# Last token tile in halves, the fold of one group between two low-rank products of the next, and the turn of x1 moved by one head set

## The chip, the cores and the metric

One core of a Trainium2 chip runs the whole program. The metric is the device time of one execution in microseconds (us). Three runs of the kernel before gave 1171.68, 1172.78 and 1173.58 us; the median is 1172.78.

## What is computed

The input x is 4 sequences of 1024 tokens with 256 features, all in f32. Cut to what matters:

```python
# attention, 16 heads of 128 in 4 head sets, windows of 64 tokens, each sees itself and the one before
q, k, v = x @ Wq, x @ Wk, x @ Wv
attn = softmax(mask(q @ k.T / sqrt(128)))
x = layernorm(x + (attn @ v) @ Wo)
# experts: 8, top 2 by x @ gate_w.T, the two weights softmaxed over the tokens of a sequence
for e in range(8):
    c = weight of expert e for each token, or 0
    h_e = silu(x @ w_up.T + 2 * (x @ up_A[e].T @ up_B[e].T)) * (x @ w_gate.T + 2 * (x @ gate_A[e].T @ gate_B[e].T))
    mixed += c * h_e
    lora_down += 2 * (c * h_e) @ down_A[e].T @ down_B[e].T
x = layernorm(x + mixed @ w_down.T + lora_down)
```

## The kernel before

**Staging.** Two phases run one after the other on the same core. The attention phase works on 16 groups of 256 tokens (`NG`); group 0, a hardware loop over groups 1 to 13 (on TensorE to 14), then the rest. The expert phase works on 8 groups of 512 tokens (`NG2`), each in 6 hidden chunks `j` (`HC`), five of 128 rows and the last of 64. Every matrix product in f32 is made of parts: an operand is split in a high part (a copy rounded by ScalarE) and a low part (the rest, subtracted by VectorE), and `product` multiplies high by high, high by low and low by high, so three matmuls stand for one. Transposes and scores are plain f32.

**Order.** There is no scheduler. Each engine has its own hand-written program, and the order of the calls is the order of execution. Engines wait for each other by counting semaphores (`wait_ge`, and `need`, which leaves out waits for zero).

**A pass of the attention loop on TensorE.** For each of four head sets `g`: `transpose_prob(i, g)`, `scores` of the next set, `project_q` of the one after that, `head_out(i, g)` (prob times v), and `project_out` of the set before, whose 24 matmuls add into one bank. In the third set (`g == 2`) the key projection `project_k(i + 1)` and `transpose_x1(i - 1)` stand between `head_out` and `project_out`; in the fourth, `project_v(i + 1)` and `gate_logits(i - 1)`. `transpose_x1` turns the normalised tile x1 of the group before (four 128x128 transposes, L712), ScalarE copies it out of the bank (`copy_x1t`, L859), SyncE stores it to DRAM for the expert phase, and the gate logits are made from it. VectorE makes the normalised tile in the second head set (`norm_apply`). On ScalarE each head set is `prob_hi` (two copies, L801), the exponents (`exps`, L815), `copy_q`, and `out_hi`; in the third set `copy_k` and `copy_x1t` follow. VectorE divides prob by its row sums (`normalise`, L998).

**A group of the expert phase.** A token has two experts. For chunk j TensorE makes `base` (up and gate products with expert 0's low-rank part), ScalarE `silu` (L1555), VectorE `gate` (L1648) and `scale` by the token's weight (L1656). Then `delta` (low-rank difference to expert 1) is added in the same banks and the same is done for expert 1; `mix` (L1665) adds both. `part_hi_of` (ScalarE, L1565) and `part_lo_of` (VectorE, L1616 through `lo_part`) split expert 0's value and the mixed one. TensorE multiplies them one chunk later: `down_low_rank` into the banks `yb[0]` and `yb[1]` (three matmuls for each expert, two in the last chunk), and `down` into the output banks `ob`, partly ahead of the delta products, partly behind. `ahead = (TT2, 0)[j] if j < 2 else HALF` says how many of four token tiles go ahead.

**The end of a group** runs in the next one. In its chunk 0 VectorE masks both low-rank sums (`mask_y`, L1682), subtracts (`sum_y`, L1686), ScalarE takes the high part (`y_hi_of`, L1575) and VectorE the low one (`y_lo_of`). In its chunk 1 TensorE does `down_low_rank` of chunk 0 and then `fold(n - 1)`: 12 matmuls that multiply the masked low-rank sums with `down_B` into `ob`. VectorE adds the residual (`add_out`, L1697), takes mean and variance (`bn_stats`, `bn_aggr`, L1703 to L1717), GpSimd raises the variance to -0.5 (`rstd_of`, L1346), VectorE applies it (`norm_apply`, L1723), and SyncE stores.

**The last group** has nothing behind it, so these steps run as one chain after the loop. On TensorE:

```python
            down_low_rank(NG2 - 1, HC - 1)
            down(NG2 - 1, HC - 1)
            fold(NG2 - 1)
```

On VectorE the two masks, the difference and the low part work on all 512 tokens; then residual and statistics are done for tokens 0 to 255 and 256 to 511 in turn, and the apply for each half.

## Time and profile before

| what | value |
|---|---|
| median of three runs | 1172.78 us |
| the profiled execution | 1172.16 us |
| its span (first to last instruction) | 1170.4 us |
| TensorE busy | 1153.6 us, 8290 matmuls |
| VectorE busy | 857.6 us |
| ScalarE busy | 623.7 us |
| GpSimd busy | 67.8 us |
| attention phase | about the first 744 us |

Times in the rows are from the span's start. A TensorE matmul in the trace is longer than the distance to the next one, since they overlap; so a run of matmuls is measured by its starts, or two equal runs are compared. A row that stands for several instructions gives the time from the first start to the last end. The time behind the last instruction, up to the span's end, is the last store.

### The profile page before, as it was taken

What the parts mean: (1) busy time and instruction counts of PE and PEld (TensorE: products, weight loads), DVE (VectorE), ACT (ScalarE), POOL (GpSimd) and SP (SyncE); (2) the same over time, 40 slices, a digit from 0 to 9 for tenths busy, and PEclk for the clock granted to TensorE, in tenths of its full rate; (3) what the DMA queues carried; (4) which work ended last, traced back from release to release, by engine and by line L of the source; (5) the groups of instructions that cost most, each with busy time, mean ns of one, the idle gap of its engine ahead of it and who ended that gap; (6) DMA issues with size and microseconds to landing.
All of it is one profiled execution on the core that took longest, in us unless ns stands there. A gap on an engine that the chain in (4) does not pass through costs nothing.

```text
span 1170.4 us, 24074 instructions
## 1 busy us (share of the span) xinstructions
PE 1153.6 (99%) x8290; PEld 1078.3 (92%) x8290; DVE 857.6 (73%) x2595; ACT 623.7 (53%) x1788; POOL 67.8 (6%) x81
## 2 busy tenths in 40 slices
PE   9999999999999999999999999999999999999995
PEld 8999999999999999999999999888888888888884
DVE  6786676676676766766766788778778787788776
ACT  7766666665656656566666668434333333333321
POOL 4000000000000000000000002300000000000000
PEclk9999999999999999999999999999999999999997
DMA  7040100101101001001001001302021120202001
GB/s 225 19 156 10 36 13 23 36 0 36 35 1 36 27 9 36 27 9 36 13 23 36 9 18 60 121 1 73 21 73 40 62 68 29 72 18 72 19 19 36
DMA packets 38480, 48.33 MB, mean 41 GB/s; under 512 B 2472, under 2 KB 27752, under 8 KB 38440
## 3 DMA queue, kind: packets, MB, share of 16 engines
q1 hardware_dynamic: 38440, 47.83, 12.7%
q8 instruction: 22, 0.36, 0.1%
q14 instruction: 18, 0.15, 0.1%
HBM read 34.15 MB, written 12.88 MB: 40 GB/s over the span
## 4 chain that ended last, share of the span: by engine, by line
PE 89%; DVE 5%; ACT 3%; issue 2%; DMA 0%; POOL 0%; DVEq 0%; POOLq 0%; SPq 0%; ACTq 0%
PE bank L97 73%; PE bank L652 9%; PE bank L670 5%; PE bank L720 1%; DVE raw L1656 1%; ACT attn_prob L815 1%; ACT wo_area L1565 1%; DVE raw L1648 1%; DVE wo_area L1616 1%; PE bank L712 1%; DVE raw L1665 1%; ACT raw L1555 1%; DVE raw L1682 0%; DMA raw<-wk 0%; DVE attn_neg_s L986 0%
## 5 line engine op out<-in xcount | busy, mean ns | idle before, releaser
L815 ACT ACTIVATE attn_prob<-attn_neg_s,attn_neg_max 128x128 f32<-128x128 f32 x512 | 198.8, 391 | 110.3 <-DVE attn_neg_max L986 110.3
L97 PE MATMUL bank<-x1t_in,split_area 128*128 128x256 f32 x1908 | 241.7, 282 | 0.9 <-DVE split_area L959 0.7
L97 PEld LDWEIGHTS bank<-x1t_in,split_area 128*128 128x128 f32 x1908 | 229.0, 188 | 1.4 <-DVE split_area L959 0.9
L97 PE MATMUL bank<-wo_area,attn_o_sb 128*128 128x256 f32 x1536 | 189.8, 280 | 0.0
L97 PEld LDWEIGHTS bank<-wo_area,attn_o_sb 128*128 128x128 f32 x1536 | 181.5, 188 | 0.2
L959 DVE TENSOR_TENSOR turned<-bank,turned 128x512 fp32r<-128x512 f32 x128 | 82.5, 686 | 100.0 <-ACT turned L801 99.8
L1565 ACT ACTIVATE wo_area<-raw 128x512 fp32r<-128x512 f32 (+1 forms) x96 | 60.7, 632 | 159.9 <-DVE raw L1665 95.7
L97 PE MATMUL bank<-wo_area,split_area 128*128 128x512 f32 x552 | 142.9, 393 | 2.1 <-DVE wo_area L1616 1.8
L801 ACT ACTIVATE turned<-bank 128x512 fp32r<-128x512 f32 x128 | 69.8, 594 | 127.6 <-PE bank L670 127.6
L652 PE MATMUL bank<-attn_kt,attn_q_sb 128*128 128x128 f32 x1024 | 124.8, 275 | 0.0
L97 PEld LDWEIGHTS bank<-wo_area,split_area 128*128 128x128 f32 x552 | 101.2, 188 | 25.0 <-DVE wo_area L1616 5.4
L652 PEld LDWEIGHTS bank<-attn_kt,attn_q_sb 128*128 128x128 f32 x1024 | 119.5, 192 | 0.1
L1555 ACT ACTIVATE raw<-bank 128x512 f32<-128x512 f32 (+1 forms) x96 | 57.3, 597 | 96.9 <-PE bank L97 96.5
L97 PE MATMUL bank<-turned,attn_v_sb 128*128 128x256 f32 x768 | 101.9, 282 | 0.0
L815 ACT ACTIVATION_READ_ACCUMULATOR attn_prob<-attn_neg_s,attn_neg_max 128x1 f32 x512 | 96.4, 188 | 0.0
L1648 DVE TENSOR_TENSOR raw<-raw,bank 128x512 f32<-128x512 f32 (+1 forms) x96 | 65.8, 685 | 41.6 <-ACT raw L1555 39.4
L97 PEld LDWEIGHTS bank<-turned,attn_v_sb 128*128 128x128 f32 x768 | 95.4, 188 | 0.0
L1616 DVE TENSOR_TENSOR wo_area<-raw,wo_area 128x512 fp32r<-128x512 f32 (+1 forms) x96 | 66.5, 692 | 38.8 <-ACT wo_area L1565 37.6
L998 DVE TENSOR_TENSOR attn_prob<-attn_prob,attn_row_inv 128x512 f32<-128x512 f32 x128 | 89.7, 700 | 4.4
L995 DVE RECIPROCAL attn_row_inv<-attn_row_sum 128x4 f32<-128x4 f32 x128 | 22.6, 177 | 93.3 <-ACT attn_prob L815 93.3
L959 DVE TENSOR_TENSOR attn_o_sb<-bank,attn_o_sb 128x512 fp32r<-128x512 f32 x128 | 82.5, 686 | 5.5 <-ACT attn_o_sb L833 2.4
L986 DVE CUSTOM_DVE_ANT_0 attn_neg_s<-bank,attn_mask 128x128 f32<-128x128 f32 x384 | 86.4, 286 | 0.0
(177 smaller groups left out, 1659.1 us busy)
## 6 DMA issues: line engine op xcount, KB each, us to landing
attn_xt_raw<-x_t SPq DMA_DIRECT2D x16, 256.0 KB, 2.6
attn_x_res<-x SPq DMA_DIRECT2D x16, 256.0 KB, 2.8
x_dram<-x_cur SPq DMA_DIRECT2D x16, 256.0 KB, 3.0
x1t_dram<-x1t_cur SPq DMA_DIRECT2D x16, 256.0 KB, 2.1
x1t_in<-x1t_dram SPq DMA_DIRECT2D x8, 512.0 KB, 6.9
ffn_x_res<-x_dram SPq DMA_DIRECT2D x8, 512.0 KB, 3.8
out<-ffn_summed SPq DMA_DIRECT2D x7, 512.0 KB, 2.9
raw<-wo SPq DMA_DIRECT2D x4, 512.0 KB, 5.1
```

The costliest lines, as they stand in the source:

```text
L97: last = eng.matmul(out, stationary(a, c), moving(b, c), start=start and m == 0, stop=stop and m == n - 1, skip_group_check=True)
L652: last = pe.matmul(sp[b][:, t * P:(t + 1) * P], q_sb[:, w, 2 * pair:2 * pair + 2, :], kt[:, g, w * WIN:w * WIN + 2 * WIN], start=True, sto ...
L670: last = pe.transpose(po[b][:, t * P:(t + 1) * P], prob[:, 4 * b + t, :], ident[:, :])
L801: act.activation(pt_sb[:, HI, 2 * b:2 * b + 2, :].rearrange("p w n -> p (w n)"), po[b][:, :], ACT.Copy).then_inc(pt_hi, 1)
L815: last = act.activation(out, src, ACT.Exp, bias=neg_max[:, n:n + 1], scale=-1.0, accum_out=row_sum[:, n:n + 1])
L959: return dve.tensor_tensor(out, src, hi.bitcast(F32), ALU.subtract)
L986: last = dve.tensor_tensor_reduce(out=neg_s[:, n, :], in0=sp[b][:, t * P:(t + 1) * P], in1=m[:, :], scale=-SCALE, scalar=BIG, op0=ALU.add, ...
L998: dve.tensor_tensor(tiles, tiles, row_inv[:, 4 * b:4 * b + 4].unsqueeze(2).to_broadcast([P, 4, P]), ALU.mult).then_inc(prob_ready, 1)
L1555: act.activation(gated[rows_of(j), k, :], sums(j)[0], ACT.Silu).then_inc(silu_done, 1)
L1565: act.activation(parts[j % 2][rows, k, HI, :], (gated, mixed_sb)[k][rows, 0, :], ACT.Copy).then_inc(part_hi, 1)
L1616: return dve.tensor_tensor(out_, src, hi.bitcast(F32), ALU.subtract)
L1648: dve.tensor_tensor(gated[rows, k, :], gated[rows, k, :], sums(j)[1], ALU.mult).then_inc(gate_done, 1)
```

## The change

There are three edits.

1. In the attention loop and group 14, `transpose_x1(i - 1)` on TensorE moves from the third head set, behind `project_k`, to the fourth, behind `transpose_prob`. `copy_x1t(i - 1)` on ScalarE moves from the end of the third set to behind `prob_hi` of the fourth. Group 15 keeps both where they were.
2. In the expert phase, chunk 1 of groups 1 to 7, `fold(n - 1)` stands between expert 0's and expert 1's part of `down_low_rank`.
3. In the last group, the last chunk's second expert, the sums behind it, and the normalisation work on halves of 256 tokens. The whole down projection of the chunk before goes behind the delta products. The normalisation of the last four tiles is shared: ScalarE does tiles 0, 1 and 3 as x * rstd + shift, with shift = -mean * rstd made by VectorE, and VectorE does tile 2.

```diff
@@ attention, TensorE and ScalarE
                     transpose_prob(i, g)
+                    if g == 3 and not first and not last:
+                        transpose_x1(i - 1)
...
-                        if not first:
+                        if last:
                             transpose_x1(i - 1)
...
+                    if g == 3 and not first and not last:
+                        copy_x1t(i - 1)
...
-                        if not first:
+                        if last:
                             copy_x1t(i - 1)
@@ expert phase
+        def part_of(h):
+
+            return (slice(0, GT2), 0) if h is None else (slice(h * GT, (h + 1) * GT), h)
@@ SyncE, the last stores
-            for half in range(2):
-                store(NG2 - 1, HALF * half, HALF * (half + 1))
+            sp_.wait_ge(norm_done, TT2 * (NG2 - 1) + HALF)
+            sp_.dma_start(out_tiles[NG2 - 1][:, 0:HALF, :], summed[:, 0:HALF, :]).then_inc(out_stored, 16)
+            sp_.wait_ge(norm_done, TT2 * (NG2 - 1) + HALF + 1)
+            sp_.wait_ge(last_norm, 1)
+            sp_.dma_start(out_tiles[NG2 - 1][:, HALF:TT2, :], summed[:, HALF:TT2, :]).then_inc(out_stored, 16)
@@ TensorE
+            def last_low_rank(n, j, k, h=None):
+
+                cols, later = part_of(h)
+                pe.wait_ge(part_lo, 2 * (HC * n + j) + k + 1 + later)
+                last = down_product(pe, yb[k][:, cols], lambda a, c: down_a_sb[:, a, j, :],
+                                    lambda a, c: parts[j % 2][:, k, a, cols], j, weights_first=True,
+                                    start=False, stop=True)
+                if h != 0:
+                    last.then_inc(y_done, 1)
...
-                        down_low_rank(*before)
                         if j == 1 and not first:
+                            down_low_rank(*before, (0,))
                             fold(n - 1)
-                        ahead = (TT2, 0)[j] if j < 2 else HALF
+                            down_low_rank(*before, (1,))
+                        else:
+                            down_low_rank(*before)
+                        ahead = (TT2, 0)[j] if j < 2 else 0 if last and j == HC - 1 else HALF
...
-            down_low_rank(NG2 - 1, HC - 1)
-            down(NG2 - 1, HC - 1)
+            last_low_rank(NG2 - 1, HC - 1, 0)
+            last_low_rank(NG2 - 1, HC - 1, 1, 0)
+            last_low_rank(NG2 - 1, HC - 1, 1, 1)
+            down(NG2 - 1, HC - 1, 0, HALF)
+            down(NG2 - 1, HC - 1, HALF, TT2)
             fold(NG2 - 1)
@@ ScalarE
+            def last_apply(n, t):
+
+                act.wait_ge(shift_ready, 1 + t // HALF)
+                act.activation(summed[:, t, :], summed[:, t, :], ACT.Identity, bias=shift[:, t:t + 1],
+                               scale=rstd[:, t:t + 1]).then_inc(norm_done, 1)
...
-            y_hi_of(NG2 - 1)
+            for h in range(2):
+                y_hi_of(NG2 - 1, h)
+            for t in (0, 1, 3):
+                last_apply(NG2 - 1, t)
@@ VectorE
+            def last_shift(n, half):
+
+                at = slice(HALF * half, HALF * (half + 1))
+                dve.wait_ge(rstd_ready, TT2 * n + HALF * (half + 1))
+                dve.scalar_tensor_tensor(out=shift[:, at], in0=mean_var[:, at, 0], scalar=-1.0, in1=rstd[:, at],
+                                         op0=ALU.mult, op1=ALU.mult).then_inc(shift_ready, 1)
...
-            for half in range(2):
-                add_out(NG2 - 1, HALF * half, HALF * (half + 1))
-                norm_stats(NG2 - 1, HALF * half, HALF * (half + 1))
-            for half in range(2):
-                norm_apply(NG2 - 1, HALF * half, HALF * (half + 1))
+            add_out(NG2 - 1, 0, HALF)
+            norm_stats(NG2 - 1, 0, HALF)
+            add_out(NG2 - 1, HALF, TT2)
+            tile_stats(NG2 - 1, HALF, TT2)
+            last_shift(NG2 - 1, 0)
+            norm_stats(NG2 - 1, HALF, TT2, stats_before=True)
+            last_shift(NG2 - 1, 1)
+            dve.tensor_scalar(summed[:, HALF, :], summed[:, HALF, :], mean_var[:, HALF, 0:1], rstd[:, HALF:HALF + 1],
+                              ALU.subtract, ALU.mult).then_inc(last_norm, 1)
```

On TensorE, in a pass of the attention loop, between the key projection (bank1) and the scores of the next head set. Before:

```order
L97 MATMUL bank1<-x1t_in,split_area 128x256 x11
L712 MATMUL bank7<-ident,x1_cur 128x128 [waits logit_copied,x1_ready]
L712 MATMUL bank7<-ident,x1_cur 128x128 x3
L97 MATMUL bank6<-wo_area,attn_o_sb 128x256 [waits o_lo]
L97 MATMUL bank6<-wo_area,attn_o_sb 128x256 x23
L661 REGISTER_ALU
L670 MATMUL bank4<-ident,attn_prob 128x128 [waits o_lo,prob_ready]
L670 MATMUL bank4<-ident,attn_prob 128x128 x3
L670 MATMUL bank5<-ident,attn_prob 128x128 [waits o_lo,prob_ready]
L670 MATMUL bank5<-ident,attn_prob 128x128 x3
```

and now:

```order
L97 MATMUL bank1<-x1t_in,split_area 128x256 x11
L97 MATMUL bank6<-wo_area,attn_o_sb 128x256 [waits o_lo]
L97 MATMUL bank6<-wo_area,attn_o_sb 128x256 x23
L661 REGISTER_ALU
L670 MATMUL bank4<-ident,attn_prob 128x128 [waits o_lo,prob_ready]
L670 MATMUL bank4<-ident,attn_prob 128x128 x3
L670 MATMUL bank5<-ident,attn_prob 128x128 [waits o_lo,prob_ready]
L670 MATMUL bank5<-ident,attn_prob 128x128 x3
L712 MATMUL bank7<-ident,x1_cur 128x128 [waits logit_copied,x1_ready]
L712 MATMUL bank7<-ident,x1_cur 128x128 x3
```

The turn (bank7) moved behind the transposes of prob; the output projection (bank6) now follows the key projection directly.

On TensorE, in chunk 1 of an expert group, where bank4 and bank5 are the low-rank sums of expert 0 and 1, ffn_y_parts is the fold's operand, and bank0 takes the delta products:

```order
 L97 MATMUL bank4<-wo_area,split_area 128x512 [waits part_lo,y_read2]
 L97 MATMUL bank4<-wo_area,split_area 128x512 x2
-L97 MATMUL bank5<-wo_area,split_area 128x512 [waits part_lo]
-L97 MATMUL bank5<-wo_area,split_area 128x512 x2
 L97 MATMUL bank6<-split_area,ffn_y_parts 128x256 [waits y_lo]
 L97 MATMUL bank6<-split_area,ffn_y_parts 128x256 x5
 L97 MATMUL bank7<-split_area,ffn_y_parts 128x256 x6
+L97 MATMUL bank5<-wo_area,split_area 128x512 [waits part_lo]
+L97 MATMUL bank5<-wo_area,split_area 128x512 x2
 L97 MATMUL bank0<-ffn_z_delta,up_b_sb 128x512 [waits gate_done]
```

Expert 1's three matmuls moved behind the twelve of the fold.

On VectorE, from the gate product of expert 1 in the last chunk to the low part of the folded sums. Before:

```order
L1648 TENSOR_TENSOR raw<-raw,bank 64x512 [waits silu_done]
L1656 TENSOR_TENSOR raw<-raw,ffn_rows 64x512 [waits gate_done]
L1665 TENSOR_TENSOR raw<-raw 64x512 [waits part_lo,part_hi,scale_done]
L1616 TENSOR_TENSOR wo_area<-raw,wo_area 64x512 [waits part_hi]
L1682 TENSOR_TENSOR raw<-bank,ffn_rows 128x512 [waits y_done,y_lo]
L1682 TENSOR_TENSOR raw<-bank,ffn_mask_second 128x512 [waits y_done,second_ready]
L1686 TENSOR_TENSOR raw<-raw 128x512 [waits y_read2]
L1616 TENSOR_TENSOR ffn_y_parts<-raw,ffn_y_parts 128x512 [waits y_hi]
```

and now, with the changed kernel's line numbers:

```order
L1697 TENSOR_TENSOR raw<-raw,bank 64x256 [waits silu_done] x2
L1707 TENSOR_TENSOR raw<-raw,ffn_rows 64x256 [waits gate_done] x2
L1717 TENSOR_TENSOR raw<-raw 64x256 [waits part_lo,part_hi,scale_done] x2
L1664 TENSOR_TENSOR wo_area<-raw,wo_area 64x256 [waits part_hi] x2
L1737 TENSOR_TENSOR raw<-bank,ffn_rows 128x512 [waits y_done,y_lo]
L1737 TENSOR_TENSOR raw<-bank,ffn_mask_second 128x256 [waits y_done,second_ready]
L1742 TENSOR_TENSOR raw<-raw 128x256 [waits y_read2]
L1737 TENSOR_TENSOR raw<-bank,ffn_mask_second 128x256 [waits y_done,second_ready]
L1742 TENSOR_TENSOR raw<-raw 128x256 [waits y_read2]
L1664 TENSOR_TENSOR ffn_y_parts<-raw,ffn_y_parts 128x256 [waits y_hi] x2
```

Each step but expert 0's mask is now two of half the width, step by step for both halves.

## Rows read from the trace of the kernel before

**Rows 1.** The page: busy us, share of the span and instructions of each engine.

```profile
PE 1153.6 (99%) x8290; PEld 1078.3 (92%) x8290; DVE 857.6 (73%) x2595; ACT 623.7 (53%) x1788; POOL 67.8 (6%) x81
```

**Rows 2.** Waits of TensorE's weight loads: us in total, times, longest.

```profile
PEld bank L97 <- DVE wo_area L1616: 5.4, 8, 1.0
```

**Rows 3.** Timeline of TensorE, attention loop: start us, us, line, out<-in, shape, count.

```profile
409.86 0.60 PE L712 MATMUL bank<-ident,x_cur 128*128 128x128 f32 x4
410.21 3.08 PE L97 MATMUL bank<-wo_area,attn_o_sb 128*128 128x256 f32 x24
413.13 1.03 PE L670 MATMUL bank<-ident,attn_prob 128*128 128x128 f32 x8
414.00 1.95 PE L652 MATMUL bank<-attn_kt,attn_q_sb 128*128 128x128 f32 x16
```

**Rows 4.** Timeline of TensorE, group 0, the same output projection behind its key projection.

```profile
46.69 2.90 PE L97 MATMUL bank<-wo_area,attn_o_sb 128*128 128x256 f32 x24
```

**Rows 5.** Timeline of VectorE and ScalarE in the same loop pass, [idle before <- releaser].

```profile
407.55 0.69 DVE L998 TENSOR_TENSOR attn_prob<-attn_prob,attn_row_inv 128x512 f32<-128x512 f32 x1
...
410.57 0.60 ACT L859 ACTIVATE x1t_cur<-bank 128x512 f32<-128x512 f32 x1
...
416.65 0.40 ACT L815 ACTIVATE attn_prob<-attn_neg_s,attn_neg_max 128x128 f32<-128x128 f32 x1 [1.80 <-DVE attn_neg_max L986]
```

**Rows 6.** Timeline of TensorE: low-rank products in chunks 1 and 2 of group 2, chunk 1 of 6.

```profile
854.65 0.84 PE L97 MATMUL bank<-wo_area,split_area 128*128 128x512 f32 x3
855.82 0.98 PE L97 MATMUL bank<-wo_area,split_area 128*128 128x512 f32 x3 [0.32 <-DVE wo_area L1616]
...
864.96 1.52 PE L97 MATMUL bank<-wo_area,split_area 128*128 128x512 f32 x6
...
1063.10 1.86 PE L97 MATMUL bank<-wo_area,split_area 128*128 128x512 f32 x6
```

**Rows 7.** Timeline of VectorE beside the first of these.

```profile
854.29 0.68 DVE L1616 TENSOR_TENSOR ffn_y_parts<-raw,ffn_y_parts 128x512 fp32r<-128x512 f32 x1
855.07 0.69 DVE L1616 TENSOR_TENSOR wo_area<-raw,wo_area 128x512 fp32r<-128x512 f32 x1
```

**Rows 8.** Timeline of all engines, the last chunk and the chain behind it.

```profile
1149.25 0.68 DVE L1648 TENSOR_TENSOR raw<-raw,bank 64x512 f32<-64x512 f32 x1
...
1150.17 0.87 PE L97 MATMUL bank<-split_area,wo_area 128*128 128x256 f32 x6
...
1150.88 0.86 PE L97 MATMUL bank<-ffn_z_delta,up_b_sb 128*128 128x512 f32 x3
...
1152.47 0.60 ACT L1555 ACTIVATE raw<-bank 64x512 f32<-64x512 f32 x1 [1.16 <-PE bank L97]
...
1156.64 0.50 PE L1269 MATMUL bank<-wo_area,split_area 128*128 128x512 f32 x1 [3.04 <-DVE wo_area L1616]
...
1157.48 0.69 DVE L1682 TENSOR_TENSOR raw<-bank,ffn_mask_second 128x512 f32<-128x512 f32 x1 [0.17 <-PE bank L1270]
...
1160.35 2.93 PE L97 MATMUL bank<-split_area,ffn_y_parts 128*128 128x256 f32 x12 [1.96 <-DVE ffn_y_parts L1616]
1162.13 0.69 DVE L1697 TENSOR_TENSOR ffn_summed<-bank,ffn_x_res 128x512 f32<-128x512 f32 x1 [1.84 <-PE bank L97]
...
1167.14 0.73 DVE L1723 TENSOR_SCALAR ffn_summed<-ffn_summed,ffn_mean_var,ffn_rstd 128x256 f32<-128x256 f32 x2 [0.27 <-POOL ffn_rstd L1346]
```

**Rows 9.** Work on 256 columns: ScalarE by shape (busy us, mean ns), VectorE's apply of four tiles.

```profile
L789 ACT ACTIVATE split_area<-raw 128x256 fp32r<-128x256 f32 x3 | 1.1, 413 | 0.0
...
1140.96 1.38 DVE L1723 TENSOR_SCALAR ffn_summed<-ffn_summed,ffn_mean_var,ffn_rstd 128x256 f32<-128x256 f32 x4
```

**Rows 10.** Windows: us, busy of PE, PEld, DVE, ACT, POOL, granted clock, DMA share, GB/s.

```profile
1157.00:1158.00 1.00, 1.00 (x9) 0.95 (x8) 0.83 (x2) 0.00 (x0) 0.00 (x0) 1.00 0.00 0
1160.00:1161.00 1.00, 0.66 (x3) 0.66 (x4) 0.29 (x1) 0.00 (x0) 0.00 (x0) 0.50 0.00 0
```

More of the change, by code:

```diff
@@ L1477, in fold @@
                 for t in range(TT2):
+                    if n_is_last(n) and t == HALF:
+                        pe.wait_ge(y_lo, n + 2)
                     last = product(pe, ob[t // 2][:, (t % 2) * D:(t % 2 + 1) * D],
@@ L1756, in group @@
                         z_lo_of(n + 1, 1 - p, 0, 1)
+                    if last and j == HC - 1:
+                        for h in range(2):
+                            gate(n, j, 1, h)
+                        for h in range(2):
+                            scale(n, p, j, 1, h)
+                        for h in range(2):
+                            mix(n, j, h)
+                        for h in range(2):
+                            part_lo_of(n, j, 1, h)
+                        continue
                     gate(n, j, 1)
```

109 lines of the change are left out of this document (66 added, 43 removed).

## The prediction

> **What bounds the kernel now.** I read the page first: TensorE is busy 99% of the span [rows 1], and in the loop of the attention phase its stream has no idle time at all, so there an edit counts only by what it adds to or takes from the stream itself. Then the waits by engine: of its weight loads' waits on VectorE's L1616, the low-rank products inside the expert phase lose 5.4 us in 8 places [rows 2]. Last the timeline of the final 20 us, where TensorE waits and one chain runs from engine to engine [rows 8]. So there are three parts, each with its own measure: the stream (A), a stall that returns per expert group (B), the last chain (C).
>
> **A, the turn of x1 in the fourth head set.** It is moved in 14 groups (tiles 0 to 13; the loop and group 14). Where it stands now, after the key projection, its four transposes take 0.35 us from their start to the next start, and the 24 products of the output projection behind them 3.08 us [rows 3]. The same 24 products in group 0, which has no turn in front of them, take 2.90 us [rows 4]: 0.18 less. Taking the turn away from there should give 0.35 + 0.18 = 0.53 us. In the new place it stands between transposes of prob and the score products. Transposes there cost 0.87 us for 8, from 413.13 to 414.00 [rows 3], so four add 0.44. Net 0.53 - 0.44 = 0.09 a group, 14 x 0.09 = **1.3 us** saved. Bounds: if the 0.18 does not come back, 0.35 - 0.44 = -0.09 a group, 1.3 us lost; 1.3 saved is the other end, and I take it, since group 0 is the nearest row, with the same instructions in the same order. ScalarE's copy of the turned tile (0.60 us) goes with it, ahead of the exponents, where ScalarE idles 1.80 us [rows 5]; it fits. What would be late if not is prob for the next transposes, and prob is started at 407.55 for transposes at 413.13 [rows 3, 5], so some 4.9 us would have to be used up first. SyncE's store of that tile goes out one head set later; behind it on its queue stands the next group's load, which itself waits for the next group's second head set. Cost nothing. In the last group nothing is moved.
>
> **B, the fold between the two experts' products.** At the second hidden chunk of a group TensorE finishes three products of expert 0 and then waits for the low part of expert 1. Undisturbed six such products span 1.52 us; at 854.65 they span to 856.80, 2.15 us, 0.63 lost; at 1063.10 they span 1.86, 0.34 lost [rows 6]. Of the seven groups that fold there, four show the first size (0.60 to 0.63), two the second, and group 1 none: 4 x 0.61 + 2 x 0.34 = **3.1 us**. With the fold (12 products) between, the wait has work over it. The fold needs y_lo: VectorE has it at 854.29 + 0.68 = 854.97, before the expert-0 products are over (854.65 + 0.84 = 855.49), and the awaited low part at 855.07 + 0.69 = 855.76 [rows 7]; the fold holds TensorE for 1.42 us, twice the 0.71 from 1150.17 to 1150.88 for six such products [rows 8], until about 856.8. So neither wait remains. Behind it stand the delta products, 0.6 us earlier than now, and VectorE's add, which waits for the fold and gets it earlier too. The other two of the 8 places [rows 2] are in group 0, which folds nothing there, and at the last chunk, which the move leaves as it is. Bounds 0 and 3.1; I take 3.1.
>
> **C, the last tile.** All times on the clock of the kernel before [rows 8]. (1) The half of the down projection at 1150.17 goes behind the delta products, so these start at 1150.17 in place of 1150.88: 0.71 earlier. They wait for the gate product, which ends at 1149.25 + 0.68 = 1149.93, just in time. (2) SiLU then starts at 1151.76, not 1152.47. Halves of 256 columns: on ScalarE 0.41 us [rows 9]; on VectorE two in 0.73 and four in 1.38 [rows 8, 9], so 0.33 from start to start when nothing holds them and about 0.41 to the result, 0.44 with the handover. First SiLU half to 1152.17; gate, scale and mix of both halves are six starts at 0.33, the last mix begins 1153.84; the first high half on ScalarE runs 1153.97 to 1154.38, the low halves start 1154.40 and 1154.73 and end 1155.15. TensorE gets its last operand at 1155.20, now at 1156.64: 1.44 earlier. (3) The mask product of expert 0 stays whole and comes next, 1155.17 to 1155.86; the mask of expert 1, now at 1157.48, starts there. Then sum (0.44), mask (0.33), sum (0.44), low half (0.33): fold operand of half 0 starts 1157.40, fold at 1157.85 against 1160.35, 2.50 earlier. (4) The add waits for 6 fold products. Now they take the fold's slow form: 12 in 2.93 us at a granted clock of 0.50, which is 1.2 GHz, while it was 1.00 up to 1158 [rows 8, 10]; start to add is 1162.13 - 1160.35 = 1.78. At the full clock six products are 0.71 (1150.17 to 1150.88), with a first one 0.1 late and 0.28 of latency 1.1 us: add at 1158.95. The clock fell only after TensorE had idled 3.04 us and worked less than 2. In the changed kernel TensorE works without a break to 1151.57 (delta) + 1.42 (12 down products) + 0.47 (expert 0) = 1153.46, idles to 1154.86, has operands to about 1156.5, and idles to 1157.85: two stretches of 1.4 us. I take the full clock as likelier: no row shows idles of that size lowering it. So the add is 3.2 earlier, at the half clock 2.5. (5) From the add to the last apply 1167.14 + 0.73 = 1167.87 are 5.74 us. Shared, the chain up to the second rstd is unchanged; then a small product for the shift (0.2) and one tile (0.41) on each engine replace two tiles (0.73): 0.1 saved, bounds 0.3 either way. The store behind is the same 256 KB. Sum of C: 3.2 + 0.1 = **3.3 us**, at the half clock 2.6.
>
> The Trainium skill, page "VectorE: DVE Perf Modes", section "The TRN2 errata", speaks against halving: each instruction pays a fixed latency, many small tiles pay it per tile, and it advises tiles of at least 512 elements. The row agrees in part: 0.41 for half against 0.69 for whole is more than half. By the rule with every half waiting for the one before, C would be 0.9 smaller, which is rival 3.
>
> **Sum.** 1.3 + 3.1 + 3.3 = 7.7 us. The profiled execution took 1172.16 us (span 1170.4 and 1.8 around it); it should become 1164.5. The median of the three runs is 0.62 higher: 1172.78 - 7.7 = **1165.1**.
>
> **Rivals.** (1) Clock: the fold of the last tile still at half clock. For it: it is so now. Against: shorter idles. 0.7 less: 1165.8. (2) The 24 products keep their 3.08 us although the turn is gone, or the score products pass the 0.18 on: A gives 0 (the mean of its bounds): 1166.4. For it: the trace does not show what the 0.18 is made of, and group 0 runs while weights are still being loaded; against: the instructions and their neighbours are the same there. (3) The halves do not overlap: a VectorE half starts only 0.44 after the last. Four pairs in the chain (gate, scale, mix, low) and the low pair of y cost 0.22 or 0.11 each: 3 x 0.22 + 2 x 0.11 = 0.9: 1166.0. Against: four in 1.38. (4) The stall of B only changes its place: VectorE or ScalarE limits that chunk anyway, and TensorE waits at the next gate product. Then B is 0: 1168.2. Against: no such wait now, VectorE busy 73% [rows 1]. (5) Slower: the copy and the turn ahead of the scores push the exponents, and with them prob, onto TensorE's path: 0.60 + 0.44 = 1.04 us in 14 groups, 14.6 us, less the 6.4 of B and C: 1181.0. It decides only if ScalarE's 1.80 us of idle and the 4.9 us of prob's lead are both gone; they are not.
>
> **How the numbers follow.** Forecast 0.46; (1) 0.22; (2) 0.14; (3) 0.08; (4) 0.06; (5) 0.02; something unseen 0.02. Range 1163.8 to 1168.4: the forecast less the 0.9 by which runs of this kernel differ and 0.4 of C, up to rival 4; it holds the first five. About 0.2% (2.3 us) is what a measurement can tell from no change; every case but the last two is beyond it: faster 0.95, same 0.03, slower 0.02.
>
> **What would show it.** A: the 24 products behind the key projection at 2.90 us and no idle on TensorE. B: TensorE's waits for L1616 down from 5.4 us to about 1.5, that of group 0 and that of the last chunk. C: from the last delta to the mask of expert 1 about 4.1 us in place of 5.0; a granted clock of 1.00 in the last fold. It would be wrong if prob came late in the fourth head set, if y_lo were later than the expert-0 products, or if the halves ran one after another.

## The result: 6.3 us faster, from two of the three parts

The changed kernel takes **1166.25 us** (median of 5 runs, 1166.05 to 1166.40), the kernel before, run beside it, 1172.56 us (1171.18 to 1173.58). The ratio is 0.9947, interval [0.9937, 0.9958]. The prediction said 1165.1, range 1163.8 to 1168.4. The saving forecast was 7.7 us; 6.3 came.

The page of the changed kernel, first part; against [rows 1] the span is 5.9 us shorter and TensorE is busy 2.8 us less:

```profile
span 1164.5 us, 24092 instructions
PE 1150.8 (99%) x8292; PEld 1078.0 (93%) x8292; DVE 859.1 (74%) x2601; ACT 625.0 (54%) x1794; POOL 67.1 (6%) x81
```

These totals don't say where the 5.9 us went. The table below compares the two traces between six points: the first and the last head set's products of prob and value (attention runs from one to the other), the entry of the expert phase (the first products of z_first with up_b_sb), its last entry (the same products in the sixth chunk of the last group, the 48th time they come), the last fold, and VectorE's add behind it. These are TensorE's rows at the first four points, in the kernel before:

```profile
25.42 1.58 PE L97 MATMUL bank<-turned,attn_v_sb 128*128 128x256 f32 x12
732.40 1.67 PE L97 MATMUL bank<-turned,attn_v_sb 128*128 128x256 f32 x12
740.86 0.84 PE L97 MATMUL bank<-ffn_z_first,up_b_sb 128*128 128x512 f32 x3
1147.06 0.85 PE L97 MATMUL bank<-ffn_z_first,up_b_sb 128*128 128x512 f32 x3
```

and in the changed kernel:

```profile
25.73 1.47 PE L97 MATMUL bank<-turned,attn_v_sb 128*128 128x256 f32 x11
732.77 1.67 PE L97 MATMUL bank<-turned,attn_v_sb 128*128 128x256 f32 x12
741.23 0.84 PE L97 MATMUL bank<-ffn_z_first,up_b_sb 128*128 128x512 f32 x3
1144.32 0.85 PE L97 MATMUL bank<-ffn_z_first,up_b_sb 128*128 128x512 f32 x3
```

| stretch | before | after | saved | forecast |
|---|---|---|---|---|
| start to the first prob-value products | 25.42 | 25.73 | -0.31 | 0 |
| attention (part A) | 706.98 | 707.04 | -0.06 | 1.3 |
| entry of the expert phase | 8.46 | 8.46 | 0 | 0 |
| expert phase to its last entry (part B) | 406.20 | 403.09 | 3.11 | 3.1 |
| last entry to the last fold (part C) | 13.29 | 10.85 | 2.44 | 2.5 |
| fold to VectorE's add (C, the clock) | 1.78 | 1.11 | 0.67 | 0.7 |
| add to the end of the span (C, normalisation) | 8.25 | 8.27 | -0.02 | 0.1 |

B and C came to within 0.12 us, A did not come at all. The stretches add up to 5.8 us, which is also the distance of the two profiled executions (1172.16 and 1166.40 us); the medians are 6.3 apart.

**A.** TensorE in the pass that [rows 3] shows, now:

```profile
407.42 2.99 PE L97 MATMUL bank<-x1t_in,split_area 128*128 128x256 f32 x24
410.25 2.90 PE L97 MATMUL bank<-wo_area,attn_o_sb 128*128 128x256 f32 x24
412.99 1.04 PE L670 MATMUL bank<-ident,attn_prob 128*128 128x128 f32 x8
413.86 0.60 PE L712 MATMUL bank<-ident,x_cur 128*128 128x128 f32 x4
414.30 1.95 PE L652 MATMUL bank<-attn_kt,attn_q_sb 128*128 128x128 f32 x16
416.00 3.07 PE L97 MATMUL bank<-x1t_in,split_area 128*128 128x256 f32 x24
418.91 1.59 PE L97 MATMUL bank<-turned,attn_v_sb 128*128 128x256 f32 x12
```

The 24 products behind the key projection fell from 3.08 to 2.90, as said, and the turn costs 0.44, from 413.86 to 414.30. But two rows on, where I had not looked, the 24 products of the query projection now take 2.91 from start to start (416.00 to 418.91). Before, they took 2.81. The rows of before that continue [rows 3], with the key projection ahead of them:

```profile
407.03 2.99 PE L97 MATMUL bank<-x1t_in,split_area 128*128 128x256 f32 x24
...
415.70 2.97 PE L97 MATMUL bank<-x1t_in,split_area 128*128 128x256 f32 x24
418.51 1.59 PE L97 MATMUL bank<-turned,attn_v_sb 128*128 128x256 f32 x12
```

From the key projection to the prob-value products: before 418.51 - 407.03 = 11.48, after 418.91 - 407.42 = 11.49. Nothing is gained. Over a whole pass of the loop the new order is even 0.02 us longer, 45.53 against 45.51. The six traces of this case with one turn in the old place spend 706.86 to 706.99 us in attention, the four with it in the new place 707.04 to 707.16: A is worth nothing, or 0.1 to 0.2 us the wrong way. The trace of the kernel before held the answer: in group 0, the place I took my 2.90 from, the query products are slow too:

```profile
52.01 3.07 PE L97 MATMUL bank<-x1t_in,split_area 128*128 128x256 f32 x24
```

**B.** Waits of the weight loads: VectorE's line L1616 is L1664 now, and the row of [rows 2] has become

```profile
PEld bank L97 <- DVE wo_area L1664: 1.5, 2, 1.0
```

and TensorE at the place of [rows 6], the fold between two runs of three products, none with idle time ahead:

```profile
855.11 0.84 PE L97 MATMUL bank<-wo_area,split_area 128*128 128x512 f32 x3
855.79 1.57 PE L97 MATMUL bank<-split_area,ffn_y_parts 128*128 128x256 f32 x12
857.20 0.85 PE L97 MATMUL bank<-wo_area,split_area 128*128 128x512 f32 x3
857.89 0.84 PE L97 MATMUL bank<-ffn_z_delta,up_b_sb 128*128 128x512 f32 x3
```

The low part that was waited for ends at 855.51 + 0.69 = 856.20, while the fold runs and 1.0 us before the products that need it start:

```profile
855.51 0.69 DVE L1664 TENSOR_TENSOR wo_area<-raw,wo_area 128x512 fp32r<-128x512 f32 x1
```

The waits fell by 3.9 us and the time by 3.1. A weight load's wait begins while the products ahead of it still run: at 855.82 in the kernel before, the load waits 0.75 us and the products lose 0.63.

**C.** All engines, the tail, against [rows 8]:

```profile
1147.44 0.86 PE L97 MATMUL bank<-ffn_z_delta,up_b_sb 128*128 128x512 f32 x3
...
1149.03 0.65 ACT L1586 ACTIVATE raw<-bank 64x256 f32<-64x256 f32 x2 [0.46 <-PE bank L97]
1149.45 0.74 DVE L1697 TENSOR_TENSOR raw<-raw,bank 64x256 f32<-64x256 f32 x2 [0.15 <-ACT raw L1586]
...
1152.15 0.39 PE L1273 MATMUL bank<-wo_area,split_area 128*128 128x256 f32 x1 [1.29 <-DVE wo_area L1664]
...
1153.10 0.43 DVE L1737 TENSOR_TENSOR raw<-bank,ffn_mask_second 128x256 f32<-128x256 f32 x1
...
1154.81 0.42 ACT L1608 ACTIVATE ffn_y_parts<-raw 128x256 fp32r<-128x256 f32 x1 [0.38 <-DVE raw L1742]
1155.17 1.68 PE L97 MATMUL bank<-split_area,ffn_y_parts 128*128 128x256 f32 x12 [1.24 <-DVE ffn_y_parts L1664]
1156.28 0.69 DVE L1755 TENSOR_TENSOR ffn_summed<-bank,ffn_x_res 128x512 f32<-128x512 f32 x1 [0.59 <-PE bank L97]
...
1161.25 0.16 DVE L1768 SCALAR_TENSOR_TENSOR ffn_shift<-ffn_mean_var,ffn_rstd 128x2 f32<-128x2 f32 x1 [0.86 <-POOL ffn_rstd L1357]
1161.33 0.41 DVE L1880 TENSOR_SCALAR ffn_summed<-ffn_summed,ffn_mean_var,ffn_rstd 128x256 f32<-128x256 f32 x1
1161.45 0.60 ACT L1613 ACTIVATE ffn_summed<-ffn_summed,ffn_shift,ffn_rstd 128x256 f32<-128x256 f32 x1 [0.43 <-DVE ffn_shift L1768]
```

The last fold runs at the full clock, 2.4 GHz, where [rows 10] had 0.50, 1.2 GHz: its 12 products take 1.68 us where they took 2.93. The row of that window has the granted clock as its third number from the end:

```profile
1156.00:1158.00 2.00, 0.85 (x8) 0.64 (x6) 1.65 (x6) 0.00 (x0) 0.00 (x0) 1.00 0.00 0
```

It is so in all eight traces of this case that have the changed order and the halves in the last chunk: 1.68 us for the fold each time.

### The profile page after: what moved, and what is told of

Read it like the earlier page. It is cut to its first block, busy times and chain, and to the rows that moved or that the text cites. A ratio compares the mean times of both kernels' runs of the same rounds, so it can differ in the third digit from the quotient of the medians.

```text
span 1164.5 us, 24092 instructions
## 1 busy us (share of the span) xinstructions
PE 1150.8 (99%) x8292; PEld 1078.0 (93%) x8292; DVE 859.1 (74%) x2601; ACT 625.0 (54%) x1794; POOL 67.1 (6%) x81
## 4 chain that ended last, share of the span: by engine, by line
PE 93%; DVE 3%; ACT 2%; issue 1%; DMA 0%; POOL 0%; SPq 0%; POOLq 0%; DVEq 0%; ACTq 0%
PE bank L97 76%; PE bank L652 9%; PE bank L670 5%; PE bank L720 1%; ACT attn_prob L817 1%; PE bank L712 1%; PE bank L1273 1%; PE bank L1274 1%; DMA raw<-wk 0%; DVE raw L1697 0%; DVE raw L1717 0%; DVE wo_area L1664 0%; DVE attn_neg_s L990 0%; DVE raw L1707 0%; DVE attn_o_sb L963 0%
## 5 line engine op out<-in xcount | busy, mean ns | idle before, releaser
L97 PE MATMUL bank<-wo_area,attn_o_sb 128*128 128x256 f32 x1536 | 187.3, 278 | 0.0
L1597 ACT ACTIVATE wo_area<-raw 128x512 fp32r<-128x512 f32 (+2 forms) x97 | 60.8, 628 | 157.8 <-DVE raw L1717 93.6
L1586 ACT ACTIVATE raw<-bank 128x512 f32<-128x512 f32 (+2 forms) x97 | 57.3, 592 | 94.6 <-PE bank L97 94.3
L1697 DVE TENSOR_TENSOR raw<-raw,bank 128x512 f32<-128x512 f32 (+2 forms) x97 | 65.8, 679 | 42.0 <-ACT raw L1586 39.8
L1664 DVE TENSOR_TENSOR wo_area<-raw,wo_area 128x512 fp32r<-128x512 f32 (+2 forms) x97 | 68.3, 705 | 38.3 <-ACT wo_area L1597 36.9
```

The source lines that it names most:

```text
L97: last = eng.matmul(out, stationary(a, c), moving(b, c), start=start and m == 0, stop=stop and m == n - 1, skip_group_check=True)
L1586: act.activation(gated[rows_of(j), k, cols], sums(j)[0][:, cols], ACT.Silu).then_inc(silu_done, 1)
L1597: act.activation(parts[j % 2][rows, k, HI, cols], (gated, mixed_sb)[k][rows, 0, cols], ACT.Copy).then_inc(part_hi, 1)
L1664: return dve.tensor_tensor(out_, src, hi.bitcast(F32), ALU.subtract)
L1697: dve.tensor_tensor(gated[rows, k, cols], gated[rows, k, cols], sums(j)[1][:, cols], ALU.mult).then_inc(gate_done, 1)
```

## Experiments

Each kernel was run beside the kernel before on the same chip, which took 1172.05 us (1171.15 to 1172.85) there for the first four and 1172.32 for the others. A ratio is to that kernel. Across experiments ratios are safer to compare than times, as the kernel before took 1172.56 beside the changed one. The stretches are those of the table above.

### One part at a time

**The turn alone**: the kernel before with

```diff
                     transpose_prob(i, g)
+                    if g == 3 and not first and not last:
+                        transpose_x1(i - 1)
...
-                        if not first:
+                        if last:
                             transpose_x1(i - 1)
```

and the same for copy_x1t on ScalarE.

> The kernel before with the turn of x1 (and its copy) in the fourth head set, and nothing else changed. Theory 1 (the pace is passed on): the output projection behind the key projection falls from 3.08 to about 2.90 us, the turn costs 0.44 in place of 0.35, and the query projection of the fourth head set rises from 2.97 to 3.07; a pass of the loop stays at 45.52 us, the kernel within 0.3 us of the one before. Theory 2 (the prediction): the query projection keeps 2.97, a pass takes 45.43 us, the kernel gains 1.3 us.

Measured 1172.37 us (1171.47 to 1173.79, 11 runs), ratio 1.0003 [0.9994, 1.0012]; attention 707.16 against 706.98. Theory 1 holds in the trace: the 24 products behind the key projection take 2.90, the turn 0.44, the query products 3.08, and a pass is 45.53 us. A gains nothing.

This execution also had the half clock earlier in the last chain than [rows 10], 0.74 in the window 1155 to 1156 and 0.50 from 1156 on, so that the last entry lies 15.57 us ahead of the add, not 15.07, with the same code in the last chunk.

**The fold alone**: the kernel before with

```diff
-                        down_low_rank(*before)
                         if j == 1 and not first:
+                            down_low_rank(*before, (0,))
                             fold(n - 1)
+                            down_low_rank(*before, (1,))
+                        else:
+                            down_low_rank(*before)
```

> The kernel before with the fold between the two experts' low-rank products, and nothing else. Theory 1: the six stalls are gone and none comes up elsewhere, 3.1 to 3.2 us gained. Theory 2 (the stall moves to another place, part of the 6.3 us came from interplay): under 2.5 us gained, with a new wait of TensorE's weight loads in chunk 1 or 2.

Measured 1169.16 (1167.83 to 1169.75, 8 runs), ratio 0.9973 [0.9963, 0.9984]: 2.9 less. Its expert phase is 403.11 against 406.20, 3.09 less, and no new wait of TensorE's weight loads appears. Theory 1.

**The halves of the last tile alone**: all of the change in the last chunk and behind it, nothing else.

```diff
-                        ahead = (TT2, 0)[j] if j < 2 else HALF
+                        ahead = (TT2, 0)[j] if j < 2 else 0 if last and j == HC - 1 else HALF
...
-            down_low_rank(NG2 - 1, HC - 1)
-            down(NG2 - 1, HC - 1)
+            last_low_rank(NG2 - 1, HC - 1, 0)
+            last_low_rank(NG2 - 1, HC - 1, 1, 0)
+            last_low_rank(NG2 - 1, HC - 1, 1, 1)
...
```

> The kernel before with the last tile in halves and the shared normalisation, and nothing else. Theory 1: 3.1 to 3.3 us gained, add of the first half 9.6 us after the start of the last chunk's low-rank stall products' run as in the changed kernel; the granted clock is 1.00 in the last fold. Theory 2 (the halves gain less, the full clock was chance): 2.4 to 2.6 us, with a granted clock of 0.50 in the last fold.

Measured 1169.18 (1168.42 to 1170.52, 11 runs), ratio 0.9976 [0.9967, 0.9985]: 2.9 less. Last entry to add 11.96, before 15.07, so 3.1 less in the trace; the fold is at the full clock. Theory 1 by the trace; by the times alone, the interval (1.8 to 3.9 us) holds both theories.

**Fold and halves, the turn in its old place.**

> The changed kernel with the turn of x1 back in the third head set. Theory 1: within 0.3 us of the changed kernel, about 6.3 us gained over the kernel before. Theory 2: 1.3 us slower than the changed kernel, 5 us gained.

Measured 1166.19 (1165.85 to 1166.40, 5 runs), ratio 0.9948 [0.9935, 0.9962], the time of the changed kernel. 2.9 + 2.9 = 5.8, measured together 5.9: B and C add up, and the turn's place gains nothing.

### What a turn costs, and where

**Turn behind the scores**, in the changed kernel:

```diff
                     transpose_prob(i, g)
-                    if g == 3 and not first and not last:
-                        transpose_x1(i - 1)
                     if not (last and g == 3):
                         scores(i + (g + 1) // KV, (g + 1) % KV)
+                    if g == 3 and not first and not last:
+                        transpose_x1(i - 1)
```

> The changed kernel, but the four transposes of x1 stand behind the score products of the fourth head set instead of ahead of them, so the score products follow prob's transposes directly, as in the kernel before, and the turn stands directly in front of the 24 query-projection products. Theory 1, the pace of a run of products follows from its direct neighbours: the query products behind the scores took 2.97 us in the pass of the kernel before and 3.07 in the changed one; here they have a new neighbour, and whichever of the two they take, the pass changes by some 0.1 us (45.56 to 45.46 or 45.66), 1.4 us over 14 groups: 1164.8 or 1167.6. Theory 2, the runs of one pass trade the slow pace among them and their sum is fixed: the pass stays within 0.02 us of 45.56 and the time within 0.3 us of 1166.2.

Measured 1166.68 (1166.40 to 1167.60, 5 runs), ratio 0.9950 [0.9936, 0.9963]. Attention 707.06. The median is 0.4 above that of the changed kernel, a little more than the second theory allowed. The trace, of the slowest of the five executions (1167.60), has nothing of it in the stretch that was edited: a pass is 45.53 us, and what is longer is the start (first prob-value products at 26.35, against 25.73) and the time around the span (2.4 us, against 1.9).

**Turn and gate logits dealt out otherwise**, in the changed kernel: the turn behind the scores of the third head set, the logits of the gate behind prob's transposes of the fourth.

```diff
                     transpose_prob(i, g)
                     if g == 3 and not first and not last:
-                        transpose_x1(i - 1)
+                        gate_logits(i - 1)
...
                         scores(i + (g + 1) // KV, (g + 1) % KV)
+                    if g == 2 and not first and not last:
+                        transpose_x1(i - 1)
...
                         project_v(i + 1)
-                        if not first:
-                            gate_logits(i - 1)
```

> The changed kernel with the blocks around the turn dealt out otherwise, to have fewer changes between kinds of work: the turn of x1 stands in the third head set behind the score products, with its copy on ScalarE there, and the small products of the gate logits, until now behind the value projection, stand in the fourth head set behind prob's transposes. Theory 1 (a change of kind in the stream costs time, some 0.05 to 0.1 us each, as the 0.18 us behind the key projection suggested): a pass gets shorter by 0.1 to 0.2 us, 1.4 to 2.8 us over 14 groups, 1163.4 to 1164.8. Theory 2 (the pace is only passed on from run to run): within 0.5 us of 1166.2. The other side: the copy in the third head set holds ScalarE 0.60 us ahead of exponents with less idle time in front; if prob comes late, each group loses up to 0.6 us, 1174.6.

Measured 1166.61 (1166.18 to 1166.95, 5 runs), ratio 0.9950 [0.9936, 0.9963]; attention 707.08. A pass is 45.49 us, 0.04 less, far from the 0.1 to 0.2 of theory 1, and the last groups give it back. In all twelve traces with one turn a group, in four orders of the blocks, attention takes 706.86 to 707.16 us.

**Three turns**: the four transposes issued three times over in the 14 groups, in one run in the new place, in the other in the old (fold and halves kept in both).

```diff
-                for c in range(DC):
-                    for t in range(TT):
-                        last = pe.transpose(...)
+                for _ in range(1 if isinstance(i, int) else 3):
+                    for c in range(DC):
+                        for t in range(TT):
+                            last = pe.transpose(...)
```

> The changed kernel, with the four transposes of x1 issued three times over in each of the 14 groups of the loop, in their new place ahead of the score products. It prices a turn there: two more turns are 8 more transposes a group. Theory 1 (a turn costs the same wherever it stands, 0.44 us, four transposes at 0.109 from start to start, and the runs of products around it only trade their paces): 2 x 14 x 0.44 = 12.2 us more than 1166.3, 1178.5, the same as with the turn in its old place. Theory 2 (the place matters: in the new one a turn costs 0.44 and takes the slow pace with it, 0.1 us more a turn): 1181.3.

> The same three turns of x1 with the turn in its old place, behind the key projection; the fold and the halves are those of the changed kernel. Theory 1 (the same price in both places): 1178.5, within 0.5 us of the run with three turns in the new place, and the 24 products of the output projection behind the turn keep their 3.08 us, not more. Theory 2 (the prediction's: a turn in the old place costs 0.35 itself and the products behind it are slowed by what stands in front; each turn more lengthens that run again): 0.35 + 0.18 a turn, 1181.1. Theory 3 (the slow pace is a matter of the first transposes alone, each further turn costs 0.43 and no more): 1178.3.

Measured 1178.42 (1178.26 to 1179.61, 5 runs), ratio 1.0054 [1.0040, 1.0068], in the new place, and 1178.41 (1177.96 to 1178.68, 5 runs), ratio 1.0051 [1.0037, 1.0064], in the old. The attention stretch grew from 707.04 to 719.30 and from 706.98 to 719.20, 12.26 and 12.22 for 28 turns: **0.44 us a turn in either place**. Theory 2 of either run is out by more than 2 us; theories 1 and 3 of the second lie 0.2 apart, too close to tell. The old place with three turns reads

```profile
416.34 1.47 PE L713 MATMUL bank<-ident,x_cur 128*128 128x128 f32 x12
417.57 3.08 PE L97 MATMUL bank<-wo_area,attn_o_sb 128*128 128x256 f32 x24
420.48 1.03 PE L670 MATMUL bank<-ident,attn_prob 128*128 128x128 f32 x8
```

Eight more transposes lengthen the block from 0.35 to 1.23 us, 0.11 each, and the products behind keep 3.08. So 0.35 for the turn is too short by what stands at its end: the first product behind it carries the rest. One line's instructions in the kernel before, the first three of the 24 products, ns min/median/max:

```profile
L97 PE MATMUL bank<-wo_area,attn_o_sb x3: 281/281/364, 410.2 to 410.5; 128*128 128x256 f32 x3
```

364 - 281 = 0.08 us of the first product belong to the turn: 0.35 + 0.08 = 0.43. With that, of the 0.18 only 0.10 was a matter of pace, and the query products, 2.81 before and 2.91 now, took that 0.10 over.

### Inside the tail

**Fillers in the old tail**: the kernel before, with products in the two idle stretches (`filler(n)` issues n of them into a bank that nothing reads).

```diff
-            down_low_rank(NG2 - 1, HC - 1)
+            down_low_rank(NG2 - 1, HC - 1, (0,))
+            filler(12)
+            down_low_rank(NG2 - 1, HC - 1, (1,))
             down(NG2 - 1, HC - 1)
+            filler(7)
             fold(NG2 - 1)
```

> The kernel before with products that nothing reads in the two stretches of the last tile in which TensorE waits: 12 ahead of the low-rank products of expert 1, 7 ahead of the last fold. Nothing else is changed. It prices the granted clock in the last fold by itself. Theory 1 (the clock falls because TensorE is idle there, and the fold of 12 products takes 1.68 us in place of 2.93): the add of the first half, which waits for six of them, comes 0.7 us earlier, so 1171.3 against 1172.05, and the spread between executions shrinks to some 0.4 us from 1.7. Theory 2 (the fold's length does not reach the end, since VectorE is late for other reasons): 1172.0 with the same spread. If the extra products are in the way of the chain (they are 1.4 and 0.8 us long against 3.0 and 2.9 of idle time), slower by what they overrun, up to 0.5.

Measured 1171.76 (1171.47 to 1172.46, 11 runs), ratio 0.9995 [0.9986, 1.0004]. The medians are 0.56 apart, but the interval takes in no change. All 11 executions have a mean clock of 0.998 to 0.999, those of the kernel before beside them 0.994 to 0.998; the spread is 1.0 us against 1.5, not the 0.4 of theory 1. The fillers took 2.91 and 1.79 us, longer than expected, and TensorE still idled 0.31 and 0.40 behind them, so they were not in the way. The trace is plainer: the fold has the old place in the chain (13.31 behind the last entry, before 13.29), it runs at the full clock, and the add comes 1.11 behind its start, not 1.78:

```profile
1160.90 1.68 PE L97 MATMUL bank<-split_area,ffn_y_parts 128*128 128x256 f32 x12 [0.40 <-DVE ffn_y_parts L1623]
1162.01 0.69 DVE L1704 TENSOR_TENSOR ffn_summed<-bank,ffn_x_res 128x512 f32<-128x512 f32 x1 [1.17 <-PE bank L97]
```

The half clock costs 0.67 us in the fold. It does not come in every execution of the old tail: in the trace of the run with the fold alone, whose tail is the old one, TensorE idled 3.05 us and 2.02 us and the fold still took 1.68 (row below). So the spread of the kernel before is partly this: of its 15 executions here, the eight with a mean clock of 0.997 average 1172.15 us, the five with 0.995 average 1172.72. It is not all of it, as the 11 executions with the halves alone, all at 0.998 to 0.999, still spread over 2.1 us.

```profile
1154.15 0.50 PE L1269 MATMUL bank<-wo_area,split_area 128*128 128x512 f32 x1 [3.05 <-DVE wo_area L1619]
...
1157.84 1.68 PE L97 MATMUL bank<-split_area,ffn_y_parts 128*128 128x256 f32 x12 [2.02 <-DVE ffn_y_parts L1619]
```

**Normalisation by VectorE alone**, in the changed kernel (ScalarE's three applies are gone too, and the last store waits for all four tiles):

```diff
-            tile_stats(NG2 - 1, HALF, TT2)
-            last_shift(NG2 - 1, 0)
-            norm_stats(NG2 - 1, HALF, TT2, stats_before=True)
-            last_shift(NG2 - 1, 1)
-            dve.tensor_scalar(summed[:, HALF, :], ...).then_inc(last_norm, 1)
+            norm_stats(NG2 - 1, HALF, TT2)
+            for half in range(2):
+                norm_apply(NG2 - 1, HALF * half, HALF * (half + 1))
```

> The changed kernel with the normalisation of the last tile as before: VectorE alone applies mean and rstd to all four token tiles, no shift, no part on ScalarE. The halves, the fold and the turn stay. Theory 1 (the trace of the changed kernel: from the first add to the end of the last apply 5.77 us against 5.74 before, since ScalarE's apply of a 256-column tile takes 0.60 and not 0.41): the shared form is worth nothing, within 0.15 us of 1166.2. Theory 2 (the prediction's term): 0.1 us slower, 1166.3. Theory 3 (ScalarE's two applies cover each other and the store starts earlier for it): 0.3 slower, 1166.5. Only a difference over 0.3 can be told.

Measured 1166.47 (1166.01 to 1166.60, 5 runs), ratio 0.9948 [0.9934, 0.9962]. From the add to the end of the span 8.25 against 8.27. Sharing is worth nothing. The three theories lie too close for the times; the stretch decides for the first.

**Six down products ahead of delta again**, halves kept (the changed kernel with `ahead` as it was):

```diff
-                        ahead = (TT2, 0)[j] if j < 2 else 0 if last and j == HC - 1 else HALF
+                        ahead = (TT2, 0)[j] if j < 2 else HALF
```

> The changed kernel with one step of the last tile undone: six products of the last down projection stand ahead of the delta products again. The halves stay. Theory 1 (the prediction's step 1: the delta products start 0.71 us later and everything behind them too): 0.7 slower than the changed kernel, 1167.0. Theory 2 (the gate product of VectorE would have held the delta products anyway, so the step was worth less): 0.0 to 0.2, 1166.4.

Measured 1166.98 (1166.91 to 1168.41, 5 runs), ratio 0.9959 [0.9945, 0.9972]. In the trace expert 1's products start 8.53 us behind the last entry against 7.83, the 0.7 of step (1), and the fold 11.60 against 10.85. So of the 2.44 us that the last entry to the fold became shorter, about 0.7 is the order and 1.7 (13.29 - 11.60) the halves. TensorE now idles 1.99 us ahead of expert 1's products, against 1.29, and in its trace the clock falls again, in the middle of the last chain:

```profile
1154.00:1156.00 2.00, 1.53 (x7) 1.24 (x7) 1.63 (x5) 0.83 (x2) 0.00 (x0) 0.50 0.00 0
```

The fold takes 2.11 us there, and the add comes 1.54 behind its start. Of the five executions the two slowest, 1167.81 and 1168.41, have the lowest mean clocks, 0.995 and 0.994.

**Delta first, nothing else of C** (the run with the fold alone, with `ahead` changed):

```diff
-                        ahead = (TT2, 0)[j] if j < 2 else HALF
+                        ahead = (TT2, 0)[j] if j < 2 else 0 if last and j == HC - 1 else HALF
```

> The kernel before with the fold between the low-rank products and, of the last tile, only the delta products ahead of the 12 down products; no halves and no shared normalisation. Theory 1 (the steps of the tail add up: 0.7 for the order, the rest for the halves): 0.7 faster than the run with the fold alone, ratio to the kernel before 0.9967 in place of 0.9973, about 1168.4. Theory 2 (the order alone gives nothing, as TensorE then idles longer and the clock falls sooner): 1169.1.

Measured 1167.89 (1167.52 to 1168.34, 5 runs), ratio 0.9961 [0.9948, 0.9975], against 0.9973 for the fold alone; 1.4 us less by ratio, but the intervals overlap. In the trace the products of expert 1 start 8.92 us behind the last entry against 9.60, 0.68 earlier, as theory 1 has it. And in this trace theory 2 is seen as well: the clock is low from there on, and

```profile
1156.48 2.93 PE L97 MATMUL bank<-split_area,ffn_y_parts 128*128 128x256 f32 x12 [1.26 <-DVE ffn_y_parts L1619]
```

is the slow fold again. Last entry to add 14.48 us, with the fold alone 14.40: this profiled execution gave all of the 0.7 back to the clock. It is the slowest of the five and has the lowest mean clock (1168.34 us at 0.996; the fastest, 1167.52, at 0.999), so the others gave back less. How the measured 1.4 divides into the order and the clock is not settled.

## Why the prediction was right, and which step failed

**A failed, and the step that failed is "Net 0.53 - 0.44 = 0.09 a group, 14 x 0.09 = 1.3 us saved".** Both of its terms came as forecast. From the start of the key projection to prob's transposes the kernel before takes 413.13 - 407.03 = 6.10 us, the changed one 412.99 - 407.42 = 5.57, so 0.53 less, and the turn costs 0.44 in its new place. What the step put at nothing, with the likeness to group 0 as its only reason, is what follows: the 24 query products behind the scores go from 2.81 to 2.91 and take the 0.09 back. The 0.18 was also taken for one thing. 0.08 of it is the end of the turn, so that a turn costs 0.44 in both places, and the 0.10 of pace only changes the run that bears it. I compared one run of products with its counterpart in group 0 and stopped there. Over the whole stretch from the key projection to the next prob-value products, group 0 shows 2.90 and 3.07 where the loop has 3.08 and 2.97.

The sign that the prediction named for A, the 24 products at 2.90 us and no idle time on TensorE, was there in full, and still A gave nothing: the sign looked at the same short stretch as the sum. Rival 2 named the outcome (A gives 0, 1166.4 us), but gave as the reason that the 24 products keep their 3.08 or that the scores pass the time on. The 24 products did get faster, and the scores (16 products, 1.70 from first start to the next block's) are the same in both kernels.

**B was right in size and mechanism.** 3.1 forecast; 3.11 by the trace, 3.09 with the fold alone, 2.9 by the times. The waits for L1616 went from 5.4 us to 1.5, as said. Rival 4 (the stall only moves) is out, since no wait came up elsewhere.

**C was right in its chain.** Counted from the last entry, us:

| event | forecast | measured |
|---|---|---|
| delta products | 3.11 | 3.12 |
| first SiLU half | 4.70 | 4.71 |
| expert 1's products | 7.80 | 7.83 |
| mask of expert 1 | 8.80 | 8.78 |
| last fold | 10.79 | 10.85 |
| first add | 11.89 | 11.96 |

So rival 3 (halves that do not overlap) is out, and so is rival 1: the last fold is at the full clock. Its 0.7 was the right price (0.67). The prediction took the full clock because the idle stretches would be short; they were 1.29 and 1.24 us, and in none of the eight traces with this tail did the clock fall before the fold.

By the Trainium skill (page "VectorE: DVE Perf Modes", section "The TRN2 errata") each instruction pays a fixed latency, and small tiles pay it each. The trace agrees: the scale by the token's weight, whole in the kernel before and in two halves now, takes 0.68 and 0.74 us:

```profile
1153.81 0.68 DVE L1656 TENSOR_TENSOR raw<-raw,ffn_rows 64x512 f32<-64x512 f32 x1
...
1150.12 0.74 DVE L1707 TENSOR_TENSOR raw<-raw,ffn_rows 64x256 f32<-64x256 f32 x2
```

The chain still gains, because ScalarE and TensorE start on the first half while the second is under way. One term of C missed: the shared normalisation, 0.1 forecast, -0.02 measured. Step (5) gave ScalarE 0.41 us for a tile from a row of a plain activation on 256 columns. With a scale and a bias for each partition it takes 0.60, and it starts 0.12 later than VectorE's apply.

**Rival 5** (prob late, 1181.0) did not come: the passes of the loop show no idle time of 0.1 us or more on TensorE.

The error of the sum, 7.7 against the 6.3 of the medians, is A's 1.3 and the 0.1 of the normalisation. Between the two traced executions 5.8 us were saved, and of the gap to 7.7 another 0.3 is the start of the program, which differs between executions by more than that: the first prob-value products started between 25.09 and 26.35 us in the 14 traces of this case. The forecast figure, 1165.1, was off by 1.15 us, with B and C right. That the time lies within the range is owed to a range drawn out to the rivals, not to A.

No version tried beats the changed kernel beyond its own spread. The one with the fold, the halves and neither the moved turn nor the shared normalisation was not run as one kernel; by the two runs that leave out one each, it should be as fast.

## What to carry to other kernels

Where an engine's stream has no gaps, price a moved block over a whole stretch, up to a point behind which both orders agree again, and not by the runs beside it: a run's length includes what its neighbours hand to it. Where an engine waits for one late operand, work that is ready and stands behind the wait can cover it (3.1 us here, over the seven groups in which the fold moved ahead of three products). And in a chain that runs from engine to engine at the end, halves pay as long as the next half starts before the first has come through: 0.33 us from start to start against 0.44 with the handover was enough.

## What was not expected of the chip

- **Two paces.** Runs of 24 products of 128x256 go at one of two paces without idle time: inside a run the products start 113 or 118 ns apart. On top of that the first start to the second is about 0.20 us, not 0.12, where the last instruction of the block ahead starts 0.03 us before the run. The query products have the same score products directly ahead of them in both kernels, and took 2.81 us in one and 2.91 in the other, so the pace depends on blocks further off. The sum of a pass stays within 0.02 us for the orders of the changed kernel and the kernel before. What sets the pace is open.
- **The clock at the end of a program differs between executions of the same code.** Three traces have the tail of the kernel before. In one of them 3.05 and 2.02 us of idle time left the clock at 1.00 through the last fold; in the other two it had fallen to 0.50, in the turn alone already before expert 1's products. A shorter idle stretch is not safe either: with the halves but six down products ahead of delta it was at 0.50 from 1153 us on, after 1.99 us of idle time. From the last entry to the add the old tail takes 14.40, 15.07 and 15.57 us in the three traces. In the five executions of the changed kernel the mean clock was 0.998 to 0.999 and the times lie within 0.35 us, those of the kernel before within 2.4; but with the halves alone they spread over 2.1 us at the same mean clocks.
- **ScalarE's apply with scale and bias** on 128x256 takes 0.60 us, a plain activation of that size 0.42 (rows of L1613 and L1608). The two also differ in the type they write, f32 and fp32r; from a bank on 128x512, plain activations take 0.60 us to either type (the copy of x1 to f32, `prob_hi` to fp32r), so the type is not a likely cause.
